# Local attention by spans of 32 queries and 64 keys instead of 64 queries and 96 keys

### Which function is being tuned?

```python
WINDOW, HEADS, DIM_HEAD, DEPTH = 32, 16, 64, 6
def attn_layer(x, Wqkv, qs, ksc, Wo):
    q, k, v = split_heads(x @ Wqkv)
    q, k = l2norm(q) * qs, l2norm(k) * ksc
    q = q * cos * scale + rotate_half(q) * sin * scale
    k = k * cos / scale + rotate_half(k) * sin / scale
    # query i sees the keys j of its own window of 32 and of the one before, with i - 32 <= j <= i
    sim = where(mask, -max, q @ k.T * 8.0)
    return merge_heads(softmax(sim, -1) @ v) @ Wo
def ffn_layer(x, g, b, W1, b1, W2, b2):
    a, gate = split((layernorm(x) * g + b) @ W1 + b1)
    return a * gelu(gate) @ W2 + b2
for i in range(DEPTH):
    x = attn_layer(shift_tokens(x), ...) + x      # shift_tokens: half of the channels, one token later
    x = ffn_layer(shift_tokens(x), ...) + x
```

### What was edited?

- Scores: a block is now 32 queries against 64 keys. Two such blocks, with their two heads each, fill the partitions (64 and 64), so a bank holds eight columns of 64 keys (512 in all) and a unit with both halves needs two banks instead of four. The number of score products doubles (two per pair and block), each with a 64-wide stationary matrix and 64 moving columns.
- Softmax: VectorE takes the maximum of the eight columns at once and subtracts it from the bank into `probs`; ScalarE then takes one exponential per bank, in place; VectorE sums the rows and inverts.
- Probabilities are transposed as 128x128 blocks, four per bank. Attention products use 64 keys on half of the rows and 32 columns, twice as many of them; part of the values is read straight from `v_raw`, and the copies into `v_win` by DMA change to match (three per unit).
- Norms: the sums of squares of all four pieces of a unit go into one tile, and one root chain of eight steps serves keys and queries; GpSimd then multiplies each of the four pieces. The pieces are now taken in the order key, query, key, query.
- The layer norm's root is one `pow` on GpSimd instead of six small VectorE operations; the table of Exp is no longer loaded by a small activation of its own.
- Order: TensorE transposes the heads after both value projections and after the normed rows of the unit before. ScalarE takes the first bank's exponential before it copies the last two pieces of the heads. VectorE takes the second bank's maximum, difference, exponential sums and reciprocals before the rotations of the next unit. `kT`'s kept columns are copied by ScalarE.

```diff
+SEEN = 64
 HALF = P // 2
-G = 4 * KEYS
...
-CHUNKS_OF = lambda u: (2, 3, 0, 1) if u[2] == WHOLE else (2, 3)
+CHUNKS_OF = lambda u: (2, 0, 3, 1) if u[2] == WHOLE else (2, 3)
 PIECES = counted(lambda u: len(CHUNKS_OF(u)))
 BLOCKS_OF = lambda u: () if u[2] != WHOLE else (1,) if u[3] else (0, 1)
-GROUPS_OF = lambda u: 2 * len(BLOCKS_OF(u))
+GROUPS_OF = lambda u: len(BLOCKS_OF(u))
 GROUPS = counted(GROUPS_OF)
-PLACES_OF = lambda u: len(BLOCKS_OF(u)) and 2 * len(BLOCKS_OF(u)) - 1
-PLACES = counted(PLACES_OF)
+PLACES = counted(lambda u: 3 * (u[2] == WHOLE))
 
 
...
         def transpose_heads(n, p):
-            if p == 0:
-                pe.wait_ge(normed, n + 1)
-            elif p == 1:
-                pe.wait_ge(normed_late, n + 1)
-            else:
-                pe.wait_ge(joined, PIECES[n] + p + 1)
+            pe.wait_ge(normed, PIECES[n] + p + 1)
...
         def scores(i, g):
 
-            q = GROUPS[i] + g
-            if g in half_groups(i, 0):
-                pe.wait_ge(head_copied, PIECES[i] + 3)
...
+            if both_blocks(i):
+                seen = band16[:, t].unsqueeze(1).broadcast_to([P, 4, 2, SEEN])
...
-            pe.matmul(sc[:, 0:G], ident16[:], seen, start=True, stop=False, skip_group_check=True)
-            for u, (pair, block) in enumerate(group(i, g)):
-                ins = pe.matmul(sc[:, KEYS * u:KEYS * u + KEYS], qT[:, pair, block, :],
-                                kT[:, pair, HALF * block:HALF * block + KEYS],
-                                start=False, stop=True, skip_group_check=True)
+                seen = band16[:, t, 1].unsqueeze(1).broadcast_to([P, 8, SEEN])
+            pe.matmul(sc[:], ident16[:], seen, start=True, stop=False, skip_group_check=True)
+            for u in range(8):
+                pair, block = column(i, g, u)
+                for half in range(2):
+                    first = HALF * block + WIN * half
+                    ins = pe.matmul(sc[HALF * half:HALF * half + HALF, SEEN * u:SEEN * u + SEEN],
+                                    qT[:, pair, 2 * block + half, :], kT[:, pair, first:first + SEEN],
+                                    start=False, stop=True, skip_group_check=True)
             ins.then_inc(score_out, 1)
 
...
-            pe.wait_ge(probs_done, q + 1)
...
-            for u in range(4):
-                ins = pe.transpose(TR[g % 2][0:KEYS, P * u:P * u + P], probs[:, g, KEYS * u:KEYS * u + KEYS], ident[:])
+            pe.wait_ge(probs_done, GROUPS[i] + g + 1)
+            pe.wait_ge(head_copied, PIECES[i + 1] - 1 + g)
+            for k in range(4):
+                ins = pe.transpose(TR[g][:, P * k:P * k + P], probs[:, g, P * k:P * k + P], ident[:])
             ins.then_inc(prob_T, 1)
...
-        def attend(i, o):
-
...
+        def attend(i, g):
+
+            pe.wait_ge(prob_copied, GROUPS[i] + g + 1)
+            if g == 0:
+                pe.wait_ge(shifted, GROUPS[i + 1])
+                need(pe, attn_copied, 2 * WHOLES[i])
                 pe.wait_ge(v_placed, 16 * PLACES[i + 1])
-            for g in half_groups(i, o):
-                for u, (pair, block) in enumerate(group(i, g)):
-                    col = (pair - 4 * o) * P + HALF * block
-                    for h in range(2):
-                        first = HD * (2 * pair + h)
-                        ins = pe.matmul(SC[o][HD * h:HD * h + HD, col:col + HALF],
-                                        v_win[:, block, first:first + HD],
-                                        pT[:, g, P * u + HALF * h:P * u + HALF * h + HALF],
-                                        start=True, stop=True, skip_group_check=True)
+            both = both_blocks(i)
+            for k in range(4):
+                for half in range(2):
+                    for s in range(2):
+                        rows = slice(HALF * s, HALF * s + HALF)
+                        pair = 4 * g + k if both else 2 * k + s
+                        col = HALF * (pair if both else k) + WIN * half
+                        for h in range(2):
+                            first = HD * (2 * pair + h)
+                            if half == 1 and (both or s == 1):
+                                values = v_raw[rows, i % 2, first:first + HD]
+                            else:
+                                values = v_win[rows, half, first:first + HD]
+                            out_col = P * k + HALF * half + WIN * h
+                            ins = pe.matmul(SC[s][HD * h:HD * h + HD, col:col + WIN], values,
+                                            pT[rows, g, out_col:out_col + WIN],
+                                            start=True, stop=True, skip_group_check=True)
             ins.then_inc(attn_T, 1)
...
         def step(this, next):
             if keys(next):
                 transpose_x(next)
+                project_qk(next, 0)
+                project_qk(next, 1)
+            if whole(this):
+                transpose_probs(this, 0)
             if both_blocks(this):
-                scores(this, 2)
-            if keys(next):
-                project_qk(next, 0)
-            if both_blocks(this):
-                scores(this, 3)
-            if whole(this):
-                transpose_probs(this, 0)
-            if keys(next):
-                project_qk(next, 1)
-            if whole(this):
                 transpose_probs(this, 1)
             if whole(next):
                 project_qk(next, 2)
+            if whole(this):
+                attend(this, 0)
             if both_blocks(this):
-                transpose_probs(this, 2)
-                transpose_probs(this, 3)
-            if whole(this):
-                attend(this, 0)
                 attend(this, 1)
             if whole(next):
                 project_qk(next, 3)
             if whole(this):
                 project_out(this)
             if keys(next):
+                project_v(next, 0)
+            if whole(this):
+                shift_mid(this)
+            if keys(next):
+                project_v(next, 1)
+            if whole(this):
+                transpose_normed(this)
+            if keys(next):
                 transpose_heads(next, 0)
                 transpose_heads(next, 1)
             if whole(this):
-                shift_mid(this)
-            if keys(next):
-                project_v(next, 0)
+                gate_rows(this)
+                up_rows(this)
+            if both_blocks(next):
+                scores(next, 0)
             if whole(next):
                 transpose_heads(next, 2)
-            if keys(next):
-                project_v(next, 1)
-            if whole(next):
                 transpose_heads(next, 3)
-            if whole(this):
-                transpose_normed(this)
-            if whole(next):
-                scores(next, 0)
-            if whole(this):
-                gate_rows(this)
-                up_rows(this)
-            if whole(next):
-                scores(next, 1)
             if whole(this):
                 down(this, 0)
                 down(this, 1)
                 down(this, 2)
+            if whole(next):
+                scores(next, GROUPS_OF(UNITS[next]) - 1)
 
         pe.wait_ge(wo_loaded, 16)
...
         def exp(i, g):
-
-            q = GROUPS[i] + g
-            act.wait_ge(biased, q + 1)
-            need(act, prob_T, min(q, GROUPS[i]))
-            need(act, inverted, min(q, GROUPS[i]))
-            for u, (pair, block) in enumerate(group(i, g)):
-                ins = act.activation(probs[:, g, KEYS * u:KEYS * u + KEYS], SC[g % 2][:, KEYS * u:KEYS * u + KEYS],
-                                     ACT.Exp, scale=q_factor[:, pair, block:block + 1], bias=exp_bias[:, g, u:u + 1],
-                                     accum_out=rowsum[:, g, u:u + 1])
-            ins.then_inc(exp_done, 1)
+            act.wait_ge(shifted, GROUPS[i] + g + 1)
+            act.activation(probs[:, g, :], probs[:, g, :], ACT.Exp).then_inc(exp_done, 1)
...
-        def load_table(func, n):
-
-            col = 2 * WHOLES[n] + (func == ACT.Gelu)
-            act.activation(first_use[:, col:col + 1], valid[:, 0:1], func)
+        def load_gelu(n):
+
+            act.activation(first_use[:, WHOLES[n]:WHOLES[n] + 1], valid[:, 0:1], ACT.Gelu)
...
         def step(this, next):
-            if whole(this):
+            if keys(next):
+                shift_x(next)
+            if both_blocks(this):
+                exp(this, 1)
+            elif whole(this):
                 exp(this, 0)
             if keys(next):
-                shift_x(next)
-            if whole(this):
-                exp(this, 1)
+                square(next, 0)
+                square(next, 1)
+            if whole(this):
+                copy_probs(this, 0)
             if both_blocks(this):
-                exp(this, 2)
-            if keys(next):
-                square(next, 0)
-            if both_blocks(this):
-                exp(this, 3)
-            if keys(next):
```

(231 more changed lines are left out.)

184 lines of the change are left out of this document (64 added, 120 removed).

### What does the profiler show before the change?

One profiled execution on the slowest core, in us unless ns is written; L12 is line 12 of the kernel. 1 busy time (PEld: TensorE's weight loads), 2 busy tenths in 40 slices (PEclk: granted clock), 3 DMA queues, 4 the chain that ended last, 5 costly groups with the idle time before them and its releaser, 6 DMA issues. The chain is left out here.

```text
span 493.8 us, 8364 instructions; the slowest of 8 cores (481.6 to 493.8 us)
## 1 busy us (share of the span) xinstructions
PE 390.2 (79%) x2662; PEld 288.7 (58%) x2662; DVE 339.3 (69%) x1040; ACT 300.5 (61%) x801; POOL 163.3 (33%) x194
## 2 busy tenths in 40 slices
PE   0987985983689898867788888888788878877874
PEld 0874682881356676635565656565566556655763
DVE  1486465726959696758696969696969696969513
ACT  1242712431376969625979696968596769694851
POOL 0033000424434352522534444353426242625020
PEclk9987986885578888876999999998899899998785
DMA  5264695000011106001110150205020502010200
GB/s 157 65 165 135 208 267 179 1 1 0 1 32 24 43 1 193 1 28 33 35 37 29 23 199 4 64 1 188 1 66 0 189 2 64 1 34 0 66 0 9
DMA packets 18854, 31.43 MB, mean 64 GB/s; under 512 B 5680, under 2 KB 12987, under 8 KB 18043
## 3 DMA queue, kind: packets, MB, share of 16 engines
q1 hardware_dynamic: 18811, 30.90, 21.1%
HBM read 22.14 MB, written 0.10 MB: 45 GB/s over the span
## 5 line engine op out<-in xcount | busy, mean ns | idle before, releaser
L1623 POOL TENSOR_TENSOR heads<-kept,turned 128x512 f32<-128x512 f32 x54 | 68.5, 1270 | 51.6 <-DVE turned L1392 49.8
L1637 POOL TENSOR_TENSOR probs<-probs,rowinv 128x384 f32<-128x384 f32 x44 | 36.7, 843 | 139.7 <-DVE rowinv L1474 139.7
L1047 PE MATMUL bank<-wqkv,xs 128*128 128x512 f32 x108 | 67.8, 717 | 11.7 <-ACT xs L1261 6.1
L1278 ACT ACTIVATE probs<-bank,exp_bias,q_factor 128x96 f32<-128x96 f32 x176 | 73.3, 431 | 3.2 <-DVE exp_bias L1469 2.6
L1069 PEld LDWEIGHTS bank<-ident,heads 128*128 128x128 f32 x216 | 29.4, 159 | 39.5 <-DVE heads L1450 21.0
L1462 DVE TENSOR_REDUCE neg_max<-bank 128x4 f32<-128x384 f32 x44 | 24.3, 552 | 38.4 <-PE bank L1090 38.4
L1269 ACT ACTIVATE squares<-bank 128x512 f32<-128x512 f32 x54 | 32.7, 605 | 28.2 <-PE bank L1047 28.2
L1069 PE MATMUL bank<-ident,heads 128*128 128x128 f32 x216 | 35.9, 307 | 16.0 <-DVE heads L1450 16.0
L1090 PEld LDWEIGHTS bank<-kT,qT 128*128 128x128 f32 x352 | 48.0, 202 | 0.3
L1090 PE MATMUL bank<-kT,qT 128*128 128x96 f32 x352 | 48.1, 283 | 0.0
L1386 DVE TENSOR_TENSOR kept<-bank,cos_l 128x512 f32<-128x512 f32 x54 | 36.8, 681 | 7.0 <-ACT squares L1269 6.6
(11 more groups left out here) (204 smaller groups left out, 821.0 us busy)
## 6 DMA issues: line engine op xcount, KB each, us to landing
wqkv<-in_L_ffn_Wqkv SPq DMA_DIRECT2D x6, 1536.0 KB, 9.2
v_win<-v_raw SPq DMA_DIRECT2D x13, 384.0 KB, 4.0
v_win<-v_raw SPq DMA_DIRECT2D x9, 256.0 KB, 3.1
w<-in_L_ffn_W SPq DMA_DIRECT2D x6, 341.0 KB, 9.0
v_win<-v_raw SPq DMA_DIRECT2D x9, 128.0 KB, 3.4
w_ew<-in_L_ffn_ew SPq DMA_DIRECT2D x2, 512.0 KB, 4.3
w<-in_L_ffn_W SPq DMA_DIRECT2D x2, 384.0 KB
s_wk<-in_L_xattn_W_K SPq DMA_DIRECT2D x1, 512.0 KB, 8.7
```

Source lines behind the costliest of these rows:

```text
L1047: pe.matmul(QK[p % 2][:], xs[:, 0:P], wqkv[:, layer % 2, first:first + 512], start=True, stop=True).then_inc(qk_out, 1)
L1278: ins = act.activation(probs[:, g, KEYS * u:KEYS * u + KEYS], SC[g % 2][:, KEYS * u:KEYS * u + KEYS], ACT.Exp, scale=q_factor[:, pair, blo ...
L1623: pool.tensor_tensor(heads[:, p, :], kept[:, p, :], turned[:, p, :], ALU.add).then_inc(joined, 1)
L1637: pool.tensor_tensor(p, p, r, ALU.mult).then_inc(probs_done, 1)
```

### How long did it take before?

| | value |
|---|---|
| time, median of 2 runs | 497.61 us (496.68 to 498.54) |
| the profiled execution | 495.64 us, span 493.8 us on the slowest core |
| spans of the eight cores | 481.6 to 493.8 us |
| granted TensorE clock by core | 0.863 to 0.926 of full |
| PE busy | 390.2 us (79%) |
| DVE busy | 339.3 us (69%) |
| ACT busy | 300.5 us (61%) |
| POOL busy | 163.3 us (33%) |
| stretch 138 to 471 us of the span (333 us) | PE 277.5, DVE 256.9, ACT 248.1, POOL 132.1 us busy |

### What happened to the run time?

The kernel now needs 6.9% more time.

The changed kernel took 531.21 us (median of 12 runs, 525.72 to 543.69) against 496.28 us for the kernel before on the same chips: ratio 1.0686, 95% interval 1.0633 to 1.0738. It is slower by 6.9%, outside the predicted range of 485 to 522 us.

A forecast was written before the change was run, and what follows sets the result against it. It took VectorE and the four exponentials to set the local stage's 25.8 us step, the new order making about 27. Nine whole units at +1.2 us, four half units at -1 and -2 in the tail gave +5: 503 us, range 485 to 522.

The forecast's parts named there:

- VectorE's and ScalarE's work would fall: Local stage: 16 exponentials of 0.43 us a unit become two of about 0.65; VectorE's own work falls about 6 us a step.
- the new order is more serial: Whole-unit step: single root after the last rotation ends at 13.8 us, second scores at 24.4, about 27 us in all.
- each of the four half units (one bank of scores) would gain 1 us: Local stage, four half units: one bank, no exponential between the head copies, so -1 us each.
- the tail would be 2 us shorter: Tail of the kernel: -2 us in the sum.
- the fine products cost no more than the coarse ones: TensorE, local stage: 64-wide score products go at the attention products' rate, 2.08 us for 64; eight old ones took 1.02.
- Its sum: Whole kernel: nine whole units at +1.2 us, four half units at -1, tail -2: +5 us, about 503 us.
- TensorE's part "hardly changes": TensorE in the local stage: its part hardly changes if 64-wide score products go at the attention products' rate.
- The other side, a step of 25 us or less: Local stage: root 2 us earlier, VectorE's relief in every step; kernel 484 us; faster by over 2% had chance 0.2.

### Why the prediction missed: the clock was left out of the sum

The main cause of the measured 6.9% is TensorE's clock. In the changed kernel it is at half (1.2 GHz) for part of every step, because the new order opens waits of 1.1 and 1.6 us close together in front of the head transposes and of up to 2.1 us in front of the transposed probabilities. With small products put into five such waits, and nothing else changed, the time fell from 1.0686 to 1.0087 of the kernel before: of some 498 us, 30 us of the 34. The same kind of products in the kernel before gave nothing measurable (0.9966, interval 0.9923 to 1.0009).

The steps show it without the totals. A step runs from one unit's input copy on ScalarE to the next unit's; the sums are means of the eight cores of each profiled execution, in us:

| kernel | steps 1 to 5 | steps 6 to 13 |
|---|---|---|
| before | 115.7 | 203.7 |
| before, with products added in its waits | 115.5 | 203.5 |
| changed | 130.9 | 219.8 |
| changed, five waits filled | 122.0 | 200.7 |
| changed, filled only around the waits for the layer norm and the late root | 122.5 | 206.3 |
| changed, with an early root for the first two pieces | 127.6 | 207.1 |
| changed, head copies ahead of the exponential | 124.5 | 208.8 |

In the last eight steps the waits cost 19 us, and without them the new order is 3 us shorter than the old one, part of which is that the old one is not at full clock in all of these steps (all at full clock they would add up to 201.4 us). Of the 15 us in the first five steps not all is the waits': there the changed kernel also ran for a time at a granted clock of 0.81, also where TensorE was busy without a gap, on all eight cores of that execution, the kernel before on two, and the filled one on none. What brings on the 0.81 no run shows. It can be kept apart roughly: over all executions, the cores fall into two groups by mean clock, and in the upper group (0.83 and more in the changed kernel, 0.89 and more in the kernel before and the filled one) the mean span is 487.6 us before, 518.0 changed and 493.7 filled. By that estimate the waits' clock is 24 us of 30, and the part that the filled kernel keeps is 6 us.

Point by point:

- **The prediction said that VectorE's and ScalarE's work would fall and that this would not shorten the step.** Right. They are busy 73 and 66 us less over the kernel, and a step of a whole unit went from 25.8 to 27.5 us or more.
- **It said that the new order is more serial, 27 us a step against 25.8.** Right in kind, and too large. At full clock in both kernels a step is 26.3 against 25.8 us: +0.5, not +1.2. The root ended 12.4 us after the first rotation, not at 13.8. Putting a second, early root back brought such a step to 25.8 us, so the single late root is all of the 0.5 us.
- **It said that each of the four half units (one bank of scores) would gain 1 us.** Right in sign, and too large. A half unit shortens the step that starts it in the changed kernel (23.5 us at full clock) and the step that finishes it in the kernel before (23.1), so two steps have to be taken together: 49.1 us against 48.9. With the whole unit's +0.5 taken off, that is a gain of some 0.3 us.
- **It said that the tail would be 2 us shorter.** Borne out with the waits filled: from the last half unit's input copy to the end the mean is 76.3 us against 78.6, where the prediction's terms make 1.8 us less. In the changed kernel as it is, it took 81.4.
- **It said that the fine products cost no more than the coarse ones.** Right at full clock: a unit's attention products took 2.04 us against 2.08, and its scores two banks of 1.15 us against four of 1.02.
- **Its sum was +5 us, 503 us.** The order with the waits filled measured +0.9%, 4 us, 503.9 us. That this agrees is luck. With the sizes measured (+0.5 for a whole unit, -0.3 for a half one, some -2.5 for the tail) the sum is +1 us. Against that, the first five steps took 122.0 us with the waits filled and 115.7 before, some 5 us more than these sizes give, and no term had that. Most of it lies in the first step and in the fifth, behind the unit that gives keys alone, where no other unit's attention runs beside the new one: 23.6 and 26.0 us against 21.6 and 21.7 (means of the eight cores). The clock is down there too (0.64 to 0.86), so how much of it is the order's stays open.
- **The step that failed: TensorE's part "hardly changes".** That was said of its products, priced at full clock, and it was taken for the whole of TensorE's part. The waits between the products were given no cost. In the steps at 1.00 of the kernel before the waits are 0.4 to 0.9 us long, and two later steps that finish a half unit were already at 0.86 and 0.93 on the slowest core. The change lengthened and joined the waits. The same 272 instructions then took 27.5 us at clock 0.94, 28.3 at 0.88 and 30.3 at 0.77. This missing term is 24 to 30 us, five to six times the sum.
- **The other side, a step of 25 us or less**, was not met either, though the root did end 1.4 us sooner than forecast. VectorE's relief did not show: it stood idle for 6.8 us between the root and the first scores, 5.6 us with the waits filled.

The Trainium skill, "TensorE: Matmul & The Clock Gate", section "A second HAM failure mode: psum-queue depth-cycling", tells of a kernel whose short idle spells between groups of matmuls made the clock go up and down. The trace here agrees: granted clock 1.00, then 0.59 and 0.50 behind two stretches of 1.5 us with 0.33 and 0.10 us of TensorE work.

What stays open: whether moving the head copies ahead of the exponential (514.4 us, 17 us less than the changed kernel) has a part at full clock, as no step between two whole units of that kernel was at 1.00 (at 0.94 one took 26.6 us, against 27.5 in the changed kernel, which suggests one); which of the three other places carries the last three tenths of what filling gives back; and why the local stage itself began 119 us into the span in the changed kernel and 116 before (means of the eight cores).

### What carries over to other kernels?

When a change moves work off the busy engines by making the order more serial, read what it does to TensorE's waits, and price TensorE's products at both levels of the clock: the clock of 1.00 in the steps before belongs to the short waits of that kernel, and here it fell with longer ones. Where the step's instructions are the same and its length is not, look at the granted clock by step before looking for a chain. A quick test is to fill the waits with products that nothing reads: here it gave back 30 of 34 us, and the same products in the kernel before gave none. A sum that agrees with such a run is still to be taken apart step by step: here terms some 4 us too large stood against some 5 us that no term had.

### What was not expected of the hardware?

- A granted clock of 0.50 came behind waits of only 1.06 and 1.57 us with a single transpose between them, in steps in which TensorE is busy 21 of 27.5 us or more; eight records of head transposes behind them took 2.11 us instead of 1.10.
- Adding 19 to 31 products of about 0.16 us to a step of the changed kernel made it 1.0 to 4.4 us shorter.
- A granted clock of 0.81 stood in the first five steps on all eight cores of one execution with TensorE busy 5.00 of 5.00 us, and on two cores of the kernel before (4.93 of 5.00), while core 0 had 1.00 in the same 5 us.
- GpSimd's `pow` on a 128x1 tile took 0.55 us, where the kernel before spent 1.6 us on the six small VectorE operations in its place (305.13 to 306.76 us of its trace).
